# One layer-norm chain emitted after the last key tile of the next attention strip, not earlier in it

**Trace summary.** The page is one execution under the profiler, slowest core; times in us unless marked ns, Lnnn a source line. Parts: engine busy times, 40 slices in busy tenths (PEclk is TensorE's granted clock), DMA queues, the critical chain, the costliest instruction groups (busy, mean ns, idle before and its releaser), DMA issues.

```text
span 3746.7 us, 57317 instructions; the slowest of 8 cores (3722.9 to 3746.7 us)
## 1 busy us (share of the span) xinstructions
PE 2709.9 (72%) x17129; PEld 1630.1 (44%) x17129; DVE 1365.4 (36%) x2102; ACT 1405.7 (38%) x3137; POOL 406.4 (11%) x728
## 2 busy tenths in 40 slices
PE   2388987565767777888837898755667777778884
PEld 1233433333444555566513333333344455556661
DVE  3444554443343333333342212034433433333333
ACT  0055553233333334444424545322333333444441
POOL 0000001000111111111100000000001111111110
PEclk9999998767888989999958999877878899999995
DMA  5523223212222323334223222222122233334330
GB/s 150 204 79 107 88 82 124 65 58 71 79 82 85 97 85 121 105 111 121 88 89 105 77 74 66 81 90 68 62 85 77 88 93 94 116 91 124 108 112 17
DMA packets 96560, 348.18 MB, mean 93 GB/s; under 512 B 16245, under 2 KB 16373, under 8 KB 94858
## 3 DMA queue, kind: packets, MB, share of 16 engines
q0 software_dynamic: 64112, 226.54, 19.6%
q1 hardware_dynamic: 32154, 117.97, 9.7%
HBM read 266.85 MB, written 77.59 MB: 92 GB/s over the span
## 4 chain that ended last, share of the span: by engine, by line
PE 49%; DVE 20%; ACT 16%; issue 8%; DMA 4%; ACTq 1%; DVEq 1%; POOLq 0%; SPq 0%; POOL 0%
PE SBp L491 11%; PE OTp L913 7%; PE OTp L532 6%; PE SBp L872 6%; DVE sqb L195 6%; DVE stats L192 6%; PE EB L752 4%; PE LBp L752 4%; PE EB L640 2%; DVE t L662 2%; PE LBp L640 2%; DVE sqb L216 2%; ACT PT L893 2%; ACT stats L203 2%; ACT stats L201 2%
## 5 line engine op out<-in xcount | busy, mean ns | idle before, releaser
L913 PE MATMUL OTp<-PT,V_buf 128*128 128x256 bf16 x4352 | 635.7, 294 | 407.1 <-ACT PT L893 402.1
L872 PE MATMUL SBp<-Qs,Ktr 128*128 128x256 bf16 x4352 | 609.1, 287 | 113.7 <-DVE rl L609 60.6
L913 PEld LDWEIGHTS OTp<-PT,V_buf 128*128 128x128 bf16 x4352 | 440.7, 105 | 529.4 <-issue 454.0
L491 PE MATMUL SBp<-lnT,wsl 128*128 128x512 bf16 x2048 | 488.2, 403 | 80.5 <-ACT Qs L498 47.5
L872 PEld LDWEIGHTS SBp<-Qs,Ktr 128*128 128x128 bf16 x4352 | 409.5, 101 | 234.5 <-issue 159.8
L932 POOL DMA_DIRECT2D Ktr<-k_scr x544 | 297.9, 548 | 1955.2 <-PE SBp L872 1775.2
L208 DVE TENSOR_TENSOR stats<-stats 128x1 f32<-128x1 f32 x256 | 40.8, 159 | 929.6 <-ACT stats L206 917.2
L491 PEld LDWEIGHTS SBp<-lnT,wsl 128*128 128x128 bf16 x2048 | 208.4, 103 | 354.8 <-issue 144.3
L880 ACT ACTIVATE Sa<-SBp 128x256 f32<-128x256 f32 x544 | 208.7, 384 | 313.4 <-PE SBp L872 279.9
L192 DVE TENSOR_REDUCE stats<-t 128x1 f32<-128x1024 f32 x160 | 195.2, 1220 | 294.2 <-ACT t L767 273.7
L893 ACT ACTIVATE PT<-Sa 128x256 bf16<-128x256 f32 x544 | 226.7, 417 | 193.0 <-ACT Sa L880 90.9
(11 more groups left out here) (110 smaller groups left out, 2748.2 us busy)
## 6 DMA issues: line engine op xcount, KB each, us to landing
Ktr<-k_scr POOLq DMA_DIRECT2D x544, 256.0 KB, 3.0
xb<-x SPq DMA_DIRECT2D x128, 512.0 KB, 3.7
y<-xb POOLq DMA_DIRECT2D x64, 512.0 KB, 3.8
q_scr<-Qs POOLq DMA_DIRECT2D x32, 512.0 KB, 4.8
k_scr<-Ktr POOLq DMA_DIRECT2D x64, 256.0 KB, 2.9
Qs<-q_scr SPq DMA_DIRECT2D x32, 512.0 KB, 5.7
xb<-fk SPq DMA_DIRECT2D x8, 512.0 KB, 6.5
xb<-wo SPq DMA_DIRECT2D x8, 512.0 KB, 6.5
```

The lines of the kernel that those rows point to most:

```text
L491: E("tensor", lambda e, wreg=wreg, kc=kc, dc=dc, bk_=bk_: e.matmul(out=SBp[:, bk_ * 512:bk_ * 512 + 512], lhsT=wsl[:, wreg * 8192 + dc * 1 ...
L872: E("tensor", lambda e, j=j, dc=dc, sp=sp, qof=qof: e.matmul(out=SBp[:, sp * 512:sp * 512 + 256], lhsT=Ktr[:, (j % 4) * 1024 + dc * 128:(j ...
L913: lst=(last and vc % 2 == 1): e.matmul(out=OTp[b_][:, col:col + 256], lhsT=V_buf[:, j * 1024 + vc * 128:j * 1024 + (vc + 1) * 128], rhs=PT ...
```

**Starting point.**

| what | value |
|---|---|
| time, median of 2 runs | 3751.86 us (3747.48 to 3756.24) |
| profiled execution: its time | 3748.2 us |
| profiled execution: its span, slowest core | 3746.7 us |
| TensorE (PE) busy | 2709.9 us, 72% |
| ScalarE (ACT) busy | 1405.7 us, 38% |
| VectorE (DVE) busy | 1365.4 us, 36% |
| chain of work that ended last | PE 49%, DVE 20%, ACT 16%, issue 8%, DMA 4% |
| PE wait at OTp L913 for ACT PT L893 | 402.1 us in 169 waits |
| ACT wait at stats L199 for DVE stats L198 | 561.3 us in 178 waits |
| PE wait at SBp L872 for DVE rl L609 | 60.6 us in 28 waits |

**Computes.**

```python
def _layernorm(x, axis=-1, eps=1e-5):
    m = jnp.mean(x, axis=axis, keepdims=True)
    v = jnp.var(x, axis=axis, keepdims=True)
    return (x - m) / jnp.sqrt(v + eps)

# attention: q, k, v = x @ W.T + b ; D = 1024
scores = jnp.einsum('bqk,bsk->bqs', q, k) / jnp.sqrt(jnp.float32(KD))
sign_mask = jnp.sign(scores)
sign_mask = sign_mask + (sign_mask == 0).astype(jnp.float32)
masked = jnp.where(causal, scores * sign_mask, -jnp.inf)   # |scores|, causal
weights = jax.nn.softmax(masked, axis=2)
out = jnp.einsum('bqs,bsv->bqv', weights, v)
return jnp.einsum('bqv,dv->bqd', out, Wo) + bo

# ffn: w is `kernel` rounded to int4 steps
y = jnp.einsum('bsd,df->bsf', x, w) + bias
lora = jnp.einsum('bsr,rf->bsf', jnp.einsum('bsd,dr->bsr', x, a), b)
return y + lora

# x: (16, 4096, 1024)
x = x + _layernorm(attn(_layernorm(x)))
x = x + _layernorm(ffn(_layernorm(x)))
```

**Patch.** One fraction in the list of pieces is changed. `lnffn_chain(0)`, the last layer norm and residual of the first query block, is emitted after tile `int(0.97 * nt)` of the next strip rather than after tile `int(0.84 * nt)`. For every `nt` here, 0.97 gives the last tile, `nt - 1`; for `nt` of 4 and 6, 0.84 gives the last tile too. Nothing else is edited.

```diff
                 main.append((0.79, ffn_h(0, 1)))
                 main.append((0.80, lnattn_b(1)))
-                main.append((0.84, lnffn_chain(0)))
+                main.append((0.97, lnffn_chain(0)))
                 spill.append((0.04, ln2t_pe(1)))
```

**Forecast.** Phase B was taken as bound by TensorE, idle where ScalarE waits for a layer norm's VectorE passes. Per sequence 7 x 0.9 - 3 x 0.7 = +4.2 us, about +8 us for two: 3760 us, 3730 to 3792.

**Effect.** Faster: a run takes 0.81% less time than it did.

The changed kernel takes 3723.4 us (median of 11 runs) against 3759.6 us (10 runs): the ratio is 0.9919, with a 95% interval of 0.9901 to 0.9937. That is about 30 us, 0.8%, less.

What follows compares the result with a forecast made beforehand.

Steps and rivals of the forecast that it cites:

- Long strips: Strips of 20 to 32 tiles: about 5.3 us removed mid-strip, more added at the end, net about +0.9 us each.
- slow restart: Matmuls running slower after TensorE's wait: 1.64 us more in the middle before, about 1.3 us at the strip's end after.
- The strip of 20 tiles: Counted among the seven strips of 20 to 32 tiles per sequence, at about +0.9 us.
- Strips of 14 to 18 tiles: The old place already held back the masks by some 5 us, so the change was put at zero.
- Strips of 8 to 12 tiles: The old chain delays the last mask and product; the new one runs beside that product: estimated -0.7 us each.
- Sum: All strips of a sequence: 7 x 0.9 - 3 x 0.7 = +4.2 us, about +8 us for two sequences.
- a stall with hidden slack: All 26 changed strips: 3.6 us saved, 6.6 us paid, +78 us, 3830 us; slower by over 2% given 0.11.

**Why the prediction was wrong.**

It forecast 3760 us (3730 to 3792), no change; the kernel took 3723.4 us, about 30 us or 0.8% less. The main cause: in the strips of 8 to 18 key tiles the chain's last two VectorE instructions, the application and the residual addition, stood ahead of the mask additions of the last tiles, and exponentials, products and row sums followed in single file behind them. With only these two instructions moved behind the masks, the ends of those twelve strips (from the last FFN product to the row sums) got 23.3 us shorter, of 27.3 us with the whole change; moved in strips of up to 20 tiles alone, the chain gained 36 us, moved in the longer ones alone nothing (ratio 0.9996).

- Long strips, "about 5.3 us" removed in the middle, 4.95 us and 1.3 us of slow restart added at the end: right. In the strip of 28 tiles TensorE's wait at the end grew from 1.14 to 6.16 us, 5.02 us, and sixteen matmuls behind it took 3.57 us rather than 1.91, at a granted clock of 0.50. Net forecast +0.9 us a strip; the twelve strips of 22 to 32 tiles measured +8.8 us, 0.7 each (+2.7 us, 0.2 each, in the kernel that moves the chain in them alone).
- The strip of 20 tiles was counted among them. It got 1.7 us shorter. With ScalarE's four steps kept at the old place and only what follows moved, its end gained nothing (+0.7 us in two strips); with the steps moved too, 5.0 us. The forecast took the wait from the strip of 28 tiles, 3.64 us; in that of 20 TensorE waited 5.75 us for the exponential behind ScalarE's steps (product at 3106.92 in the trace of before), and between the last FFN product and the end of the last mask 7.3 us went (15.16 to 7.88), rather than 5.3.
- Strips of 14 to 18 tiles, "I put them at zero": this step failed. The old chain held back the masks by some 5 us, the new one holds back the next scores by about as much, and the two were set against each other as if equal. But behind held masks two exponentials, two products and the row sums still follow in sequence before the next scores; behind held row sums come the scores at once. In the strip of 14 tiles of the second sequence the next scores started 6.25 us after the chain's end before (2867.63 to 2873.88) and 0.97 us after it now (2848.47 to 2849.44), for 2.3 us that the two masks put ahead of the chain (its first pass started 3.52 us after the last FFN product before, 5.82 now). Measured: 13.0 us off the ends of six strips, 2.2 each.
- Strips of 8 to 12 tiles, -0.7 us each, since the old chain delays the last mask and the product behind it and the new one runs beside that product: the mechanism was right, the size, for which no working was given, not. The moved chain is started by VectorE's queue, not by the tile: in the strip of 8 tiles it began just 0.53 us later, behind one mask, and 4.28 us of work after its end became 0.95. Measured: 2.6 us a strip. With the mask additions left out of both kernels, 0.6 us of 2.8 remained in the strip of 8 tiles, so there it is the masks.
- Sum: +4.2 us per sequence was forecast; the strips of the two sequences together measured -23.5 us, so about -12 each. Of the 32 us between the two sums, 13.5 lie in the strips of 14 to 18 tiles, 11.5 in those of 8 to 12 and 5.2 in those of 20.

The way in which the time could have ended slower, a stall with hidden slack so that 3.6 us is saved and 6.6 paid, did not occur: the traced stall was gone in full.

The explanation first formed from the two traces, that the gain is nothing but the masks behind the chain, also fell in one part. With the mask additions left out of both kernels it would have left no gain for the move; the move then gained about 70 us. VectorE and ScalarE each work in the order of emission. In the strip of 28 tiles the moved chain's first pass had its input at 3416.43 and started at 3425.88, directly behind the last mask, though VectorE stood idle for 4.51 us before the first mask. The Trainium skill (Perfetto Trace Analysis, Tensor Engine Instruction) has the same in four words, "ACT/DVE/GPSIMD are strict FIFO"; the trace agrees. So the moved chain pays too: its passes stand behind masks that they don't need. With the passes left at the old place, 84%, and the rest moved, the kernel took 0.9831 of the time before, about 63 us less, and the wait in the strip of 28 tiles fell from 6.16 to 3.80 us.

Open: the first parts of single strips, up to the last FFN product, differ by up to 4 us either way (in those of 14 tiles +3.7 us in one sequence, -3.6 in the other); why was not tried. Nor was it tried why the slowest cores gained 30 us where the median core gained 25.

**What to carry to other kernels.**

When a chain across engines is moved, ask for each engine's queue what then stands behind it, and count what follows in single file up to the next wait; two equal waits are not equal if one has work behind it and the other has none. Ask also what the chain will now stand behind. A chain need not be moved as a whole: its long passes can go early, where the queue is idle, and only the steps that hold up others late; here the kernel took about 63 us less rather than 30.

**What was not expected of the hardware.**

Leaving out 64 additions of 0.42 us, 27 us of VectorE work, took 54 us off the kernel with the chain at 84%, and about 94 us off the changed kernel's 3722 us (0.9919 - 0.9669 of 3752 us): far more than their own time. Where they lay says what they cost. At 84% the ends of the strips of 20 to 32 tiles got 0.85 us shorter, the time of two additions, and those of the strips of 8 to 18, where the chain holds the masks, 3.5 us. At 97%, where the masks hold the chain, they got 2.5 to 3.1 us shorter in every group from 8 tiles on. In the strip of 28 tiles the sixteen score matmuls after waits of 3.80 and 6.16 us took 3.54 and 3.57 us, at granted clocks of 0.52 and 0.50, against 1.91 us at 1.00 after 1.14 us: the lower clock cost 1.6 to 1.7 us a time either way.
